# Adding the second mixture's results by the indirect transfers, into two sums a token

## The edit

The second mixture's transfers add, as the first's do, into two sums of one row a token (`last_d`), tile by tile in turn; each waits for the addition two tiles earlier. The two sums are filled with zeros by two transfers early in the kernel. At the end one row a token of each sum is loaded and VectorE adds both to `x`, a block of 512 tokens at a time. The row number that travels with a token is now the token's own and needs no running count over its chosen experts. `meta` has 16 places, in both mixtures.

```diff
@@ -63,10 +63,10 @@
 REGION = TOK + P
 DUMMY = E * REGION
 ROW = D + 2 * E
-NOWHERE = TOK * TOPK[1]
+NOWHERE = TOK
 TILES = ((TOK - BLK) * TOPK[0] + E * (P - 1)) // P, (TOK * TOPK[1] + E * (P - 1)) // P
 FIRST = 0, TILES[0]
-XG, YS, META = 4, 4, 8
+XG, YS, META = 4, 4, 16
 SUMS = 3
 RING = 5
 C_BASE, C_STEP, C_ROW, C_TILE, C_TOKEN = 0, E, 2 * E, 2 * E + NT, 2 * E + NT + 1
@@ -77,7 +77,7 @@
                              cbig_d, floor_d, count_d, places_d, pad_d, out_d):
     region_d = [nc.dram_tensor(f"region{n}", (E * REGION + P, ROW), F32).ap() for n in range(2)]
     sums_d = [nc.dram_tensor(f"sums{n}", (NOWHERE + P, D), F32).ap() for n in range(SUMS)]
-    parts_d = nc.dram_tensor("parts", (TOK * TOPK[1], D), F32).ap()
+    last_d = [nc.dram_tensor(f"last{n}", (TOK + P, D), F32).ap() for n in range(2)]
     with ExitStack() as ctx:
         def sb(name, shape, dt=F32):
             return ctx.enter_context(nc.sbuf_tensor(name, shape, dt))
@@ -116,7 +116,7 @@
         vals = arena[:, 2 * key_width:2 * key_width + B * PAIRS * VW].rearrange("p (b i w) -> p b i w", b=B, i=PAIRS)
         ring_at = 2 * key_width + B * PAIRS * VW
         sums = arena[:, ring_at:ring_at + RING * (SUMS - 1) * D].rearrange("p (u n d) -> p u n d", u=RING, n=SUMS - 1)
-        parts = arena[:, 0:NT * TOPK[1] * D].rearrange("p (t n) -> p t n", t=NT)
+        last_sums = arena[:, 0:2 * NT * D].rearrange("p (n t d) -> p n t d", n=2, t=NT)
         w2 = nc.alloc_sbuf_tensor_at("w2", [P, 2, WCOLS], F32R, offset=arena_at + 4 * E * WEXP)
         kT = val_buf[:, 0:DK * TOK].rearrange("p (k n) -> p k n", k=DK)
 
@@ -194,7 +194,6 @@
         upto, ones, bases = count_c[:, 0:P], count_c[:, P:2 * P], count_c[:, 2 * P:]
         places = sb("places", [P, 2 * E + 2 * NT + 1])
         mask = sb("mask", [P, NT, E], BF16)
-        choice = ez
         placed = sb("placed", [P, TPB, E])
         place_top = sb("place_top", [P, TPB, 8])
         place_idx = sb("place_idx", [P, NT, 8], U32)
@@ -320,7 +319,8 @@
         sums_in = [sem(f"sums_in{u}") for u in range(RING)]
         xg_in = [sem(f"xg_in{j}") for j in range(XG)]
         ys_out = [sem(f"ys_out{j}") for j in range(YS)]
-        parts_in = [sem(f"parts_in{n}") for n in range(NT // 2)]
+        last_clear = sem("last_clear")
+        last_in = [sem(f"last_in{b}") for b in range(NBLK)]
         xt_done, xt_evac, eup_done, esilu_ready, eh_ready, eht_done, eht_evac, ey_done, ey_evac, combined = (
             sem(n) for n in ("xt_done", "xt_evac", "eup_done", "esilu_ready", "eh_ready", "eht_done", "eht_evac",
                              "ey_done", "ey_evac", "combined"))
@@ -369,11 +369,11 @@
                     sp.wait_ge(first_down_split if split <= 2 else down_split, split if split <= 2 else split - 2)
                 sp.dma_start(w_raw[:, m % RAW, :], w0_d[m]).then_inc(w_in[m % RAW], 16)
 
-            def zero_rows(n, first, tiles):
+            def zero_rows(sum_d, first, tiles, done):
 
                 src = pad_d[:, 0:D].unsqueeze(1).broadcast_to([P, tiles, D])
-                dst = sums_d[n][first:first + P * tiles, :].rearrange("(t p) d -> p t d", p=P)
-                sp.dma_start(dst, src).then_inc(sums_set, 16)
+                dst = sum_d[first:first + P * tiles, :].rearrange("(t p) d -> p t d", p=P)
+                sp.dma_start(dst, src).then_inc(done, 16)
 
             def load_experts(e, w_d):
                 sp.dma_start(experts[:, WEXP * e:WEXP * (e + 1)], w_d[e]).then_inc(experts_in, 16)
@@ -381,9 +381,11 @@
             for m in range(RAW):
                 load(m)
             for n in range(SUMS):
-                zero_rows(n, NOWHERE, 1)
+                zero_rows(sums_d[n], NOWHERE, 1, sums_set)
                 if n > 0:
-                    zero_rows(n, 0, NT - TPB)
+                    zero_rows(sums_d[n], 0, NT - TPB, sums_set)
+            for n in range(2):
+                zero_rows(last_d[n], 0, NT + 1, last_clear)
             sp.wait_ge(tr_done[0], NT)
             sp.dma_start(pad, pad_d).then_inc(pad_in, 16)
             sp.wait_ge(pad_in, 16)
@@ -475,9 +477,11 @@
                 load_rows(1, i)
             all_scattered(sum(TILES))
             sp.wait_ge(ey_done, sum(TILES))
-            for t in range(NT):
-                src = parts_d[TOPK[1] * P * t:TOPK[1] * P * (t + 1), :].rearrange("(p k) d -> p (k d)", p=P)
-                sp.dma_start(parts[:, t, :], src).then_inc(parts_in[t // 2], 16)
+            for b in range(NBLK):
+                for n in range(2):
+                    sp.dma_start(last_sums[:, n, TPB * b:TPB * (b + 1), :],
+                                 last_d[n][BLK * b:BLK * (b + 1), :].rearrange("(t p) d -> p t d", p=P)) \
+                        .then_inc(last_in[b], 16)
             for b in range(NBLK):
                 sp.wait_ge(combined, b + 1)
                 sp.dma_start(out_d[BLK * b:BLK * (b + 1), :].rearrange("(t p) d -> p t d", p=P),
@@ -604,13 +608,14 @@
             split_slab(2)
             for j in range(1, NBLK):
                 send_rows(3, j, 0, TPB)
+            pool.wait_ge(last_clear, 32)
             for i in range(FIRST[1], sum(TILES)):
                 pool.wait_ge(ey_evac, i + 1)
                 pool.wait_ge(xg_in[i % XG], 32 * (i // XG + 1))
+                pool.wait_ge(ys_out[(i - 2) % YS], 16 * ((i - 2) // YS + 1))
                 pool.indirect_dma_start(
-                    parts_d, bass.IndirectOffsetOnAxis(ap=meta[:, i % META, 0:1].bitcast(U32), axis=0),
-                    ys[:, i % YS, :], None, bounds_check=TOK * TOPK[1] - 1, oob_is_err=False) \
-                    .then_inc(ys_out[i % YS], 16)
+                    last_d[i % 2], bass.IndirectOffsetOnAxis(ap=meta[:, i % META, 0:1].bitcast(U32), axis=0),
+                    ys[:, i % YS, :], None, compute_op=ALU.add).then_inc(ys_out[i % YS], 16)
 
         @block.scalar
         def _(act):
@@ -922,15 +927,12 @@
                                     over(places[:, C_TOKEN + TPB * j:C_TOKEN + TPB * (j + 1)]))
                     chain(dve.tensor_copy(own[:, :, :, 1], cw[:]))
                 else:
-                    flat = mask[:, TPB * j:TPB * (j + 1)].rearrange("p t e -> p (t e)")
                     chain(dve.tensor_reduce(zsum[:], cw[:], AX, ALU.add))
                     chain(dve.tensor_scalar(zsum[:], zsum[:], 1e-20, None, ALU.add))
                     chain(dve.reciprocal(zrec[:], zsum[:]))
-                    dve.tensor_tensor(own[:, :, :, 1], cw[:], over(zrec[:]), ALU.mult)
-                    chain(dve.tensor_tensor_scan(choice[:].rearrange("p t e -> p (t e)"), flat, flat, 0.0,
-                                                 ALU.add, ALU.max))
-                    chain(dve.tensor_tensor(own[:, :, :, 0].bitcast(I32), choice[:],
-                                            over(places[:, C_ROW + TPB * j:C_ROW + TPB * (j + 1)]), ALU.add))
+                    dve.tensor_copy(own[:, :, :, 0].bitcast(I32),
+                                    over(places[:, C_ROW + TPB * j:C_ROW + TPB * (j + 1)]))
+                    chain(dve.tensor_tensor(own[:, :, :, 1], cw[:], over(zrec[:]), ALU.mult))
 
             def row_places(ln, j):
 
@@ -1218,14 +1220,11 @@
 
             expert_tiles(1)
 
-            for t in range(NT):
-                got = parts[:, t]
-                dve.wait_ge(parts_in[t // 2], 32)
-                chain(dve.tensor_tensor(got[:, 0:2 * D], got[:, 0:2 * D], got[:, 2 * D:4 * D], ALU.add))
-                chain(dve.tensor_tensor(got[:, 0:D], got[:, 0:D], got[:, D:2 * D], ALU.add))
-                last = dve.tensor_tensor(x[:, t, :], x[:, t, :], got[:, 0:D], ALU.add)
-                if t % TPB == TPB - 1:
-                    last.then_inc(combined, 1)
+            for b in range(NBLK):
+                part = slice(TPB * b, TPB * (b + 1))
+                dve.wait_ge(last_in[b], 32)
+                chain(dve.tensor_tensor(x[:, part], x[:, part], last_sums[:, 0, part], ALU.add))
+                dve.tensor_tensor(x[:, part], x[:, part], last_sums[:, 1, part], ALU.add).then_inc(combined, 1)
 
         @block.tensor
         def _(pe):
@@ -1700,7 +1699,7 @@
     count = np.hstack([at[:, None] <= at[None, :], np.ones((P, P)), np.tile(np.arange(E) * (REGION // P), (P, 1))])
     tile = np.arange(NT)
     places = np.hstack([np.tile(np.arange(E) * REGION, (P, 1)), np.tile(np.arange(E) * P, (P, 1)),
-                        (tile[None, :] * P + at[:, None]) * TOPK[1] - 1 - TOPK[1] * (tile[None, :] % TPB),
+                        tile[None, :] * P + at[:, None],
                         at[:, None], (tile[None, :] - TPB) * P + at[:, None]]).astype(f)
     pad = np.zeros((P, ROW), f)
     pad.view(np.int32)[:, D::2] = NOWHERE + at[:, None]
```

## The program it belongs to

```python
def _combine_weights(xt, gate_w):
    ...
    w, eidx = jax.lax.top_k(masked, K)            # K = 4
    w = w / (w.sum(-1, keepdims=True) + 1e-20)
    return jnp.zeros((T, E), xt.dtype).at[jnp.arange(T)[:, None], eidx].add(w)
xt = x.reshape(-1, H)                             # 2048 x 256
cw = _combine_weights(xt, gate_w)
out = jnp.zeros_like(xt)
for e in range(E):                                # E = 16
    a = _swiglu(xt @ expert_up_w[e].T)
    out = out + cw[:, e:e + 1] * (a @ expert_down_w[e].T)
out = out + _swiglu(xt @ shared_up_w.T) @ shared_down_w.T
...
x = x + _L1_ffn_ref(_layernorm(x, axis=-1), ...)
```

## Baseline

| | before |
|---|---|
| time, median of 3 runs | 948.79 us (947.63 to 950.79) |
| the profiled execution's own time | 947.24 us |
| its span | 945.4 us |
| TensorE matmul busy | 796.7 us (84%) |
| VectorE busy | 496.2 us (52%) |
| GpSimd busy | 470.7 us (50%) |
| DMA, mean over the span | 153 GB/s |
| first mixture's indirect additions (line 572) | 87, from 251.2 to 476.4 us |
| second mixture's indirect stores (line 610) | 79, from 718.7 to 910.8 us |

### Profiler output for the unedited kernel

How to read it: one execution, slowest core, us unless ns; L and a number is a source line. 1 busy time by engine, 2 the same in 40 slices (tenths; PEclk the granted TensorE clock), 3 DMA queues, 4 the chain that set the end, 5 groups by cost and what they waited for, 6 DMA issues and landing times.

```text
span 945.4 us, 17370 instructions
## 1 busy us (share of the span) xinstructions
PE 796.7 (84%) x4397; PEld 582.4 (62%) x4417; DVE 496.2 (52%) x1377; ACT 315.2 (33%) x681; POOL 470.7 (50%) x495
## 2 busy tenths in 40 slices
PE   5876798997899999999967777688879999999940
PEld 3555677786577767676723354467667777777730
DVE  5366665876344434443446967537533444444438
ACT  4135464443223323233333535234212333333310
POOL 2166467774355555555543633667742343434320
PEclk9999899999799999999997889859998999999985
DMA  9400057995466666666589543239633333333338
GB/s 314 161 1 23 23 197 264 311 340 186 112 102 103 106 96 96 102 104 101 84 251 392 203 136 108 93 117 405 246 119 82 101 104 105 98 104 104 93 132 318
DMA packets 106829, 145.05 MB, mean 153 GB/s; under 512 B 35562, under 2 KB 87150, under 8 KB 104176
## 3 DMA queue, kind: packets, MB, share of 16 engines
q1 hardware_dynamic: 83888, 104.07, 34.5%
q0 software_dynamic: 22848, 39.87, 18.5%
HBM read 95.35 MB, written 54.03 MB: 158 GB/s over the span
## 4 chain that ended last, share of the span: by engine, by line
PE 45%; DMA 13%; DVE 13%; POOL 10%; issue 8%; SPq 7%; ACT 3%; POOLq 0%; DVEq 0%; ACTq 0%
PE psum L1492 14%; PE psum L1511 10%; DMA sums<-w_raw,meta 6%; POOL region L554 6%; DMA meta<-region 4%; PE psum L1483 3%; PE psum L1501 3%; PE psum L1548 2%; SPq L414 1%; POOL sums L572 1%; PE psum L1577 1%; SPq L413 1%; PE psum L1243 1%; SPq L415 1%; DVE work L1148 1%
## 5 line engine op out<-in xcount | busy, mean ns | idle before, releaser
L1492 PE MATMUL psum<-arena,w_raw 128*128 x664 | 230.8, 471 | 5.9 <-issue 4.9
L572 POOL DMA_INDIRECT sums<-w_raw,meta x87 | 135.1, 1552 | 105.1 <-DMA meta<-region 72.2
L1511 PE MATMUL psum<-arena,w_raw 88*128 x664 | 170.6, 379 | 0.0
L1115 DVE COPY w_raw<-psum 88x256 f32<-88x256 f32 x166 | 69.8, 420 | 173.8 <-PE psum L1501 173.8
L554 POOL DMA_INDIRECT region<-arena,place_idx x136 | 138.4, 1018 | 40.9 <-issue 40.9
L610 POOL DMA_INDIRECT parts<-w_raw,meta x79 | 77.7, 983 | 134.8 <-ACT w_raw L743 117.8
L1492 PEld LDWEIGHTS psum<-arena,w_raw 128*128 128x128 f32 x664 | 115.0, 193 | 47.1 <-issue 12.3
L743 ACT ACTIVATE w_raw<-psum,meta 128x256 f32<-128x256 f32 x166 | 78.7, 474 | 126.6 <-PE psum L1511 125.8
L1511 PEld LDWEIGHTS psum<-arena,w_raw 88*128 88x128 f32 x664 | 112.8, 190 | 9.2
L737 ACT ACTIVATE work<-psum 128x176 f32<-128x176 f32 x166 | 52.7, 318 | 185.3 <-PE psum L1492 185.3
L1110 DVE COPY w_raw<-psum 128x256 f32<-128x256 f32 x166 | 70.4, 424 | 78.8 <-PE psum L1483 78.8
(11 more groups left out here) (254 smaller groups left out, 1275.0 us busy)
## 6 DMA issues: line engine op xcount, KB each, us to landing
w_raw<-region SPq DMA_DIRECT2D x166, 128.0 KB
arena<-in_wexp SPq DMA_DIRECT2D x32, 608.0 KB
arena<-in_keys SPq DMA_DIRECT2D x16, 1024.0 KB, 5.0
w_raw<-in_w SPq DMA_DIRECT2D x25, 384.0 KB, 5.2
arena<-parts SPq DMA_DIRECT2D x16, 512.0 KB, 9.8
region<-xn SPq DMA_DIRECT2D x34, 144.0 KB, 1.8
arena<-in_vals SPq DMA_DIRECT2D x4, 1088.0 KB, 8.4
sums<-in_pad SPq DMA_DIRECT2D x2, 1536.0 KB, 10.8
```

The source lines that it names most:

```text
L572: pool.indirect_dma_start(sums_d[i % SUMS], bass.IndirectOffsetOnAxis(ap=meta[:, i % META, 0:1].bitcast(U32), axis=0), ys[:, i % YS, :], N ...
L1115: dve.tensor_copy(hTe[0:HALF_HID, j % 2], bank[4 + j % 2][0:HALF_HID, 0:D]).then_inc(eht_evac, 1)
L1492: last = pe.matmul(bank[2 + i % 2][:, 0:2 * HID], xTe[:, i % 2, P * k:P * (k + 1)], experts[:, bass.ds(at[i] + 2 * HID * k, 2 * HID)], sta ...
L1511: last = pe.matmul(bank[6 + j % 2][:, 0:D], hTe[0:HALF_HID, j % 2, P * k:P * (k + 1)], experts[0:HALF_HID, bass.ds(at[j] + (2 * DK * HID + ...
```

## Forecast, written ahead of the run

TensorE was taken to set the pace in both mixtures and the loads to set the end. 948.8 us less 11 at the end and 4 in the first mixture gave 934 us, 928 to 941 in 8 cases of 10.

## Timing with the edit

Run time went down by 2.6%.

| | before | after |
|---|---|---|
| median of 4 runs each | 949.79 us (947.63 to 953.97) | 926.27 us (919.57 to 928.23) |
| ratio | | 0.9741, 95% interval 0.9701 to 0.9781 |
| the profiled execution's own time | 947.24 us | 927.17 us |
| its span | 945.4 us | 925.3 us |
| first mixture's additions: first and last start | 251.2 and 476.4 us (225.2 us long) | 254.3 and 466.5 us (212.2 us long) |

The spans differ by 20.1 us: 13.0 us come from the first mixture and 11.6 us from the end; 1.3 us are lost in the second mixture, 3.1 us by the later start of the first, and 0.1 us between the mixtures. So the larger part came from the first mixture, where the change alters two numbers: the places for row numbers, and the row of the sums to which a tile's padding is added (2048 instead of 8192).

The account below looks back on a forecast made before the run.

Parts of the forecast that it names:

- the first mixture: First mixture: 16 places remove most of TensorE's lost 1.27 of 50 us, at most 5.7 us over the stage; 4 taken.
- the end: After the last transfers: half the bytes loaded, eight VectorE additions, loads of 12.9 us set the end; 11 us less.
- The second mixture: Second mixture: additions at 2.15 us a tile stay below TensorE's 2.5, so the stage keeps its length.
- The clearing: Early in the kernel: writes 4.5 MB behind transfers needed sooner, while DMA engines soon fall idle; counted as nothing.
- The way to slower: Second mixture: additions landing in 5.5 us make 3.0 us a tile, losing 40 us, giving 974 us; slower had chance 0.07.

## Looking back

### Why the prediction was wrong

The direction was right and the size was not: 934 us was forecast, 928 to 941 as the range, and the median was 926.27 us. Against the 15 us forecast the profiled executions differ by 20.1: the first mixture gave 9.0 more than its term, the end 0.6 more, and 4.5 were lost in places for which nothing had been counted.

**The first mixture was the step that failed.** The forecast read TensorE's busy time in the first mixture, 48.73 of 50 us, took the missing 1.27 us as all there was to gain, 5.7 us over the stage, and counted 4. The stage became 13.0 us shorter. The mechanism was right: a place for row numbers comes free only when an addition has landed, and 16 places remove that wait. The size was misread, because busy time is not progress: a matmul took 213 ns of busy time in that stretch (48.73 us for 229) and 207 ns in the second mixture (50.00 us for 242), so part of the loss lay inside the busy time. The same row had the progress in its counts: 229 matmuls in 50 us, where the second mixture did 242 in a like stretch, 5.4% fewer, or 12 us of 225; and 34.74 us of weight loads against 36.99, 6% fewer. The stretch was also a favourable one: over the 200 us from 250 to 450 the kernel before did 903 matmuls and the changed kernel 967, 6.6% fewer.

The Trainium skill, in Perfetto Trace Analysis, section Identifying the Most-Contended Engine, says that matmul busy time is no good measure of how near TensorE is to its limit and that the busy share of the weight loads is one of the two to use. The trace agrees: in 50 us of the first mixture matmul busy time rose by 2.6%, from 48.73 to 50.00 us, and that of the weight loads by 6.5%, from 34.74 to 36.99; the stage's additions went 6.1% faster (212.2 us instead of 225.2).

**The main cause of the measured outcome is the wait for a place for row numbers, which 16 places remove.** With 16 places alone and nothing else changed the kernel took 931.57 us instead of 949.77, 18.2 of the 23.5 us. With 16 places, but each load still held until the transfer eight tiles earlier had landed, it took 950.20 us, so it is the wait and not the buffer's size or position. Each wait was short, 23.2 us in 38 waits, but it held up SyncE, which needs 2.24 us a tile to issue the loads while TensorE uses them up in 2.5 us. That SyncE makes up such waits too slowly is worked out from these two paces; no run changed SyncE's pace alone.

**The second mixture kept its length, but for more than the reason that the forecast gave.** It compared the time of a pair of additions (3.8 us to land and an estimated 0.5 us) with two tiles of TensorE, and that held: 3.9 us to land, 193.4 us for the stage instead of 192.1. It left out that the wait for a place for row numbers grows with the landing time too. With 8 places the changed kernel needed 201.6 us for this stage and 947.20 us in all, no gain that can be told from noise. So the new end pays only with the 16 places: without them the rest of the change gave 2.6 us (by the interval between 0.8 us lost and 5.9 gained), on top of them 5.3 us (926.27 instead of 931.57), though the end alone became 11.6 us shorter. In the profiled executions with 16 places 3.5 us of that went by the later start of the first mixture and 1.8 us by the second mixture (193.4 instead of 191.6).

**The wait was also there in the second mixture before.** The forecast took that stage as bound by TensorE alone, as the profiled execution showed no gap (192.1 us). With the old wait and plain stores it lasted 195.3 us when the clearing alone was added, and 195.7 with 16 places but loads that still waited for the transfer eight tiles earlier; with 16 places alone it lasted 191.6. These are single executions, so what the wait cost here on average is not shown.

**The end was sized well.** Forecast were 11 us less, with loads of 12.9 us setting the end and additions of 1.2 us on VectorE. From the last transfer's start to the end of the span the time went from 34.6 to 23.0 us, 11.6 less; an addition takes 1.23 us. The loads began 3.7 us after the last transfer's start, where the forecast had 3.2, and the span ended 6.1 us after the last landing, where it had 5.5 to 7.5. The chain of waits of the changed kernel (start, duration, what) has the loads from the first issue at 906.03 to the last landing at 919.22, 13.2 us:

```profile
906.03 0.38 SPq L482
...
911.19 8.03 DMA arena<-last
919.22 0.02 issue
919.24 1.24 DVE x L1226
```

**The clearing**, which fills the two sums with zeros, was counted as nothing. With the clearing alone added the kernel took 949.88 us instead of 949.77 (ratio 0.9992, interval 0.9952 to 1.0033), so nothing that can be measured; but in the profiled executions the first mixture's additions began at 254.3 to 257.1 us in the three kernels with the clearing and at 250.8 to 251.2 us in the three without, most of the difference arising between 76 and 130 us, after the clearing had ended, where TensorE was granted a lower mean clock (0.83 to 0.88 from 60 to 130 us, against 0.93 in the three without). Whether the clearing brings that about stays open.

**The way to slower**, additions that land in 5.5 us and set the pace, did not come: they landed in 3.9 us at the median and 5.4 at the most.

### What to carry to other kernels

Judge the headroom of a TensorE-bound stage by matmuls or weight loads per microsecond against a stretch that is surely not held up, not by busy time. Where one queue issues the loads and is nearly as slow a tile as the engine it feeds, look at that queue's own waits: by the paces here a wait of half a microsecond takes two tiles to make up, and eight more places in a tiny buffer (64 bytes a partition) were worth 18.2 us, more than the rewriting of a stage on top of them (5.3 us). Before a transfer is made slower, count every wait on its landing, not only the one between it and the next transfer.

### What the runs showed of the hardware

An indirect transfer that adds a tile of 128 rows of 1 KB costs more than one that stores it: GpSimd is busy for 1.56 instead of 0.98 us with it, it lands 3.9 instead of 2.4 us after its start, and it raises the DMA engines' busy share in the second mixture from 0.38 to 0.69 at about the same 105 GB/s. The stores had a bounds check and left a tile's padding rows out, which the additions write too. Neither is what made them quick: the kernel's other indirect stores, 136 transfers of 128 rows of 1152 bytes without a bounds check and with no row left out, took GpSimd 0.96 us and landed after 2.4 us as well. Why an addition lands later is not shown. All of it was hidden behind TensorE here, but only with the 16 places.
